# Feed-forward down products from three bf16 pieces of the inner tiles

### What does this kernel compute?

```python
def _quantize(w):
    gamma = jnp.mean(jnp.abs(w))
    return jnp.clip(jnp.round(w / (gamma + EPS)), -1.0, 1.0)
...
x1 = _bitlinear(x, w1)          # 256 -> 704
x2 = _bitlinear(x, w2)          # 256 -> 704
hidden = jax.nn.sigmoid(x1) * x2
return _bitlinear(hidden, w3)   # 704 -> 256
...
h = _layernorm(x, axis=-1) * (1 + cb) + sb
x = x + gb * _L0_ffn_ref(h, ...)
```

### Which lines change?

The hidden tile goes to a two-deep float32 buffer `hf`. ScalarE copies it to bf16 (piece 0), VectorE subtracts that from it (`rest`), ScalarE copies the rest to bf16 (piece 1), and VectorE subtracts again into a third bf16 piece. The down product becomes three bf16 products per tile and chunk against `q3`, the plain ternary w3 in bf16. The gate's row is no longer in the weights: `result` multiplies it into each chunk's sum and then adds the residual. Piece work of tile t-1 is wrapped around tanh and hidden of tile t; that of the last tile stands at the down unit.

```diff
-                pe.wait_ge(f["hid"], p * HT + t + 1)
-                m = pe.matmul(bank_d(p, j)[:, (j * D if p < 3 else 0):(j * D if p < 3 else 0) + D], hid[p % 2][0:rn, t, j * C:(j + 1) * C],
-                              w3f[0:rn, t, :], start=(t == 0), stop=(t == HT - 1))
+                pe.wait_ge(f["piece2"], p * HT + t + 1)
+                for i in range(3):
+                    m = pe.matmul(bank_d(p, j)[:, (j * D if p < 3 else 0):(j * D if p < 3 else 0) + D], hp[p % 2][i][0:rn, t, j * C:(j + 1) * C],
+                                  q3[0:rn, t, :], start=(t == 0 and i == 0), stop=(t == HT - 1 and i == 2))
...
+            def piece(p, t, i):
...
+                act.activation(hp[p % 2][i][0:rn, t, :], hf[0:rn, k % 2, :], ACT.Copy).then_inc(f[("piece0", "piece1")[i]], 1)
+
+            def tanh_pieces(p, t):
+                if t:
+                    piece(p, t - 1, 0)
+                tanh(p, t)
+                if t:
+                    piece(p, t - 1, 1)
...
-            tanh(2, 5)
+            tanh_pieces(2, 5)
+            piece(2, 5, 0)
+            piece(2, 5, 1)
             evac_pair(3)
             for t in range(HT):
-                tanh(3, t)
+                tanh_pieces(3, t)
+            piece(3, 5, 0)
+            piece(3, 5, 1)
...
-                    g3 = gabh.unsqueeze(1).broadcast_to([P, 5, D]) if i == 2 else gabh[0:64, :]
-                    if i == 2:
-                        dve.wait_ge(f["gabh"], 1)
-                    dve.scalar_tensor_tensor(out=wf, in0=wf, scalar=-MAGIC, in1=g3, op0=ALU.add, op1=ALU.mult).then_inc(f["q"], 1)
+                    dve.tensor_scalar(q3[:, 0:5, :] if i == 2 else q3[0:64, 5, :], wf, -MAGIC, None, ALU.add).then_inc(f["q"], 1)
...
+            def rest(p, t):
+                rn, k = HROWS[t], p * HT + t
+                dve.wait_ge(f["piece0"], k + 1)
+                dve.tensor_tensor(hf[0:rn, k % 2, :], hf[0:rn, k % 2, :], hp[p % 2][0][0:rn, t, :], ALU.subtract).then_inc(f["rest"], 1)
+
+            def last_piece(p, t):
+                rn, k = HROWS[t], p * HT + t
+                dve.wait_ge(f["piece1"], k + 1)
+                dve.tensor_tensor(hp[p % 2][2][0:rn, t, :], hf[0:rn, k % 2, :], hp[p % 2][1][0:rn, t, :], ALU.subtract).then_inc(f["piece2"], 1)
+
+            def hidden_pieces(p, t):
+                if t:
+                    rest(p, t - 1)
+                hidden(p, t)
+                if t:
+                    last_piece(p, t - 1)
 
             def result(p, j):
                 c = 2 * p + j
                 dve.wait_ge(f["dn_mm"], c + 1 if p == 3 else 2 * p + 2)
                 col = j * D if p < 3 else 0
-                dve.tensor_tensor(xres[:, c, :], bank_d(p, j)[:, col:col + D], xres[:, c, :], ALU.add).then_inc(f["out"], 1)
+                if c:
+                    dve.wait_ge(f["out"], c)
+                dve.tensor_tensor(dg, bank_d(p, j)[:, col:col + D], gabh, ALU.mult).then_inc(f["gated"], 1)
+                dve.wait_ge(f["gated"], c + 1)
+                dve.tensor_tensor(xres[:, c, :], dg, xres[:, c, :], ALU.add).then_inc(f["out"], 1)
...
-            hidden(2, 5)
+            hidden_pieces(2, 5)
             norm_pair(3)
+            rest(2, 5)
+            last_piece(2, 5)
             split(3)
             result(2, 0)
             result(2, 1)
             for t in range(HT):
-                hidden(3, t)
+                hidden_pieces(3, t)
+            rest(3, 5)
+            last_piece(3, 5)
             result(3, 0)
             result(3, 1)
```

More of the change, by code:

```diff
@@ L232, in build @@
         gabh = acc[:, :, :].rearrange("p a t -> p (a t)")[:, HT * D:HT * D + D]
-        hid = [part("kq", 1, i * HT * D, HT * D).rearrange("p (t n) -> p t n", t=HT) for i in range(2)]
+        hp = [[part("kq", 1, i * HT * D // 2, HT * D // 2).bitcast(BF16).rearrange("p (t n) -> p t n", t=HT) for i in range(3)],
+              [b[:, :, :].rearrange("p a b -> p (a b)")[:, 0:HT * D // 2].bitcast(BF16).rearrange("p (t n) -> p t n", t=HT) for b in (blk, xu, xtu)]]
+        hf = part("kq", 1, 3 * HT * D // 2, 2 * D).rearrange("p (i n) -> p i n", i=2)
+        dg = part("kq", 1, 3 * HT * D // 2 + 2 * D, D)
         gate1 = part("kq", 1, 2 * HT * D, 2 * D).rearrange("p (i n) -> p i n", i=2)
@@ L238, in build @@
         hsp = [part("v", 1, 2 * FH + i * 2 * C, 2 * C).bitcast(BF16).rearrange("p (k n) -> p k n", k=KT) for i in range(3)]
+        q3 = part("v", 1, 2 * FH + 10 * C, HT * D // 2).bitcast(BF16).rearrange("p (t n) -> p t n", t=HT)
         hres = part("v", 1, 2 * FH + 6 * C, 4 * C).rearrange("p (k n) -> p k n", k=KT)
@@ L265, in build @@
             "w1", "w2", "w3", "abs", "gam", "gam_sb", "div", "clip", "rnd", "q", "x1a", "x1", "xn", "t_mm", "hT",
-            "up_mm", "tanh", "hid", "dn_mm", "out", "ztanh", "zt", "nwh", "gabh", "h1", "r1", "h2", "h3")}
+            "up_mm", "tanh", "hid", "dn_mm", "out", "ztanh", "zt", "nwh", "gabh", "h1", "r1", "h2", "h3", "piece0", "rest", "piece1", "piece2", "gated")}
         ident = cst[:, IDENT:IDENT + P]
@@ L760, in tanh @@
                 act.activation(gate1[0:rn, k % 2, :], bank_u(p, t)[0:rn, 0:D], ACT.Tanh, scale=0.5).then_inc(f["tanh"], 1)
+            def piece(p, t, i):
+                rn, k = HROWS[t], p * HT + t
+                if i == 0:
+                    act.wait_ge(f["hid"], k + 1)
+                    if p == 1 and t == 0:
+                        act.wait_ge(inv_step, G * INV)
+                        act.wait_ge(x_stored[0], G * 16)
+                        act.wait_ge(x_stored[1], G * 16)
+                        act.wait_ge(x_stored[2], G * 32)
+                else:
+                    act.wait_ge(f["rest"], k + 1)
+                act.activation(hp[p % 2][i][0:rn, t, :], hf[0:rn, k % 2, :], ACT.Copy).then_inc(f[("piece0", "piece1")[i]], 1)
[5 more added lines that the diff above has]
+                    piece(p, t - 1, 1)
             def ffn(c, name):
@@ L766, in ffn @@
                 elif got and got[1] != "d":
-                    tanh(*got)
+                    tanh_pieces(*got)
+                down_unit = unit(c, name) if name in ("b", "c") else None
+                if down_unit and down_unit[1] == "d":
+                    piece(down_unit[0], HT - 1, 0)
+                    piece(down_unit[0], HT - 1, 1)
             def gates():
@@ L920, in _ @@
                         chunk_step(name, i)
-                    elif name in ("ha", "hb", "c", "d"):
+                    elif name in ("ha", "b", "hb", "c", "d"):
                         ffn(i, name)
@@ L1286, in hidden @@
                     dve.wait_ge(f["dn_mm"], 2 * (p - 1))
-                dve.scalar_tensor_tensor(out=hid[p % 2][0:rn, t, :], in0=gate1[0:rn, k % 2, :], scalar=1.0, in1=bank_u(p, t)[0:rn, D:2 * D],
+                if k >= 2:
+                    dve.wait_ge(f["piece2"], k - 1)
+                dve.scalar_tensor_tensor(out=hf[0:rn, k % 2, :], in0=gate1[0:rn, k % 2, :], scalar=1.0, in1=bank_u(p, t)[0:rn, D:2 * D],
                                          op0=ALU.add, op1=ALU.mult).then_inc(f["hid"], 1)
+            def rest(p, t):
[3 more added lines that the diff above has]
+            def last_piece(p, t):
+                rn, k = HROWS[t], p * HT + t
+                dve.wait_ge(f["piece1"], k + 1)
[6 more added lines that the diff above has]
+                    last_piece(p, t - 1)
             def result(p, j):
@@ L1293, in result @@
                 col = j * D if p < 3 else 0
-                dve.tensor_tensor(xres[:, c, :], bank_d(p, j)[:, col:col + D], xres[:, c, :], ALU.add).then_inc(f["out"], 1)
+                if c:
[3 more added lines that the diff above has]
+                dve.tensor_tensor(xres[:, c, :], dg, xres[:, c, :], ALU.add).then_inc(f["out"], 1)
             def ffn(c, name):
                 got = unit(c, name) if name in ("ha", "hb", "c", "d") else None
+                down_unit = unit(c, name) if name in ("b", "c") else None
+                if down_unit and down_unit[1] == "d":
+                    rest(down_unit[0], HT - 1)
+                    last_piece(down_unit[0], HT - 1)
                 if got and got[1] == "d":
@@ L1303, in ffn @@
                 elif got:
-                    hidden(*got)
+                    hidden_pieces(*got)
                 elif name == "x" and c in (3, 5, 7):
@@ L1359, in _ @@
                         chunk_step(name, i)
-                    elif name in ("x", "q", "ha", "hb", "c", "d"):
+                    elif name in ("x", "q", "ha", "b", "hb", "c", "d"):
                         ffn(i, name)
```

### What does the profiler show before the change?

The page is one execution under the profiler, slowest core; times in us unless marked ns, Lnnn a source line. Parts: engine busy times, 40 slices in busy tenths (PEclk is TensorE's granted clock), DMA queues, the critical chain, the costliest instruction groups (busy, mean ns, idle before and its releaser), DMA issues. The chain is left out here.

```text
span 1260.5 us, 27477 instructions
## 1 busy us (share of the span) xinstructions
PE 1168.2 (93%) x9678; PEld 815.5 (65%) x9742; DVE 975.0 (77%) x2599; ACT 916.7 (73%) x2374; POOL 371.3 (29%) x283
## 2 busy tenths in 40 slices
PE   5866999999999999999999999999999998999998
PEld 4434676666666666666666666666766666666767
DVE  4886789867995799768995799678985799688653
ACT  3857878887788877887788877888787876634321
POOL 0003223332333323333233332323332333333300
PEclk9988999999999999999999999999999999999999
DMA  5204100231004200311004200501013102410000
GB/s 152 58 26 89 22 26 10 67 53 44 6 9 94 60 10 6 86 35 43 9 14 87 58 10 10 94 25 40 10 42 62 35 1 70 85 51 2 9 10 18
DMA packets 131112, 51.60 MB, mean 41 GB/s; under 512 B 103296, under 2 KB 123584, under 8 KB 130976
## 3 DMA queue, kind: packets, MB, share of 16 engines
q1 hardware_dynamic: 130976, 49.83, 17.4%
HBM read 35.99 MB, written 13.83 MB: 40 GB/s over the span
## 5 line engine op out<-in xcount | busy, mean ns | idle before, releaser
L975 POOL TENSOR_TENSOR rho<-msq,half 128x4 f32<-128x4 f32 x64 | 65.7, 1026 | 713.7 <-DVE msq L1206 713.7
L1107 DVE SCALAR_TENSOR_TENSOR acc<-raw,cw,acc 128x1024 f32<-128x1024 f32 x192 | 262.6, 1369 | 3.3 <-ACT acc L816 0.9
L545 PE MATMUL l<-hT,wp 128*128 128x512 f32 x472 | 228.5, 607 | 8.4 <-ACT acc L816 6.0
L545 PEld LDWEIGHTS l<-hT,wp 128*128 128x128 f32 x472 | 86.1, 194 | 71.9 <-issue 65.2
L619 PE MATMUL gb_ps<-wz,hT 128*128 128x512 f32 x256 | 127.0, 618 | 0.0
L971 POOL TENSOR_TENSOR qe<-kq,qe 128x512 f32<-128x512 f32 x64 | 109.8, 1716 | 30.9 <-ACT qe L872 30.9
L696 PE MATMUL p<-wo,ogT 128*128 128x256 f32 x464 | 117.2, 393 | 0.0
L964 POOL TENSOR_TENSOR xm<-xc,cst 128x512 f32<-128x512 f32 x64 | 82.4, 1288 | 81.4 <-DMA xc<-x_scratch 75.0
L964 POOL TENSOR_TENSOR xt<-xtc,cst 128x512 f32<-128x512 f32 x64 | 105.7, 1652 | 0.7 <-DMA xtc<-xt_scratch 0.7
L834 ACT ACTIVATE v<-tr,kabs 128x128 f32<-128x128 f32 x240 | 68.5, 370 | 50.7 <-PE tr L556 50.6
L1158 DVE TENSOR_TENSOR prod<-blk,xu 128x126 f32<-128x126 f32 (+35 forms) x488 | 100.1, 246 | 1.1
(11 more groups left out here) (234 smaller groups left out, 2513.5 us busy)
## 6 DMA issues: line engine op xcount, KB each, us to landing
wp<-wqkvT SPq DMA_DIRECT2D x64, 128.0 KB, 2.2
wz<-wzT SPq DMA_DIRECT2D x8, 512.0 KB, 4.7
nt_scratch<-xtu SPq DMA_DIRECT2D x8, 512.0 KB, 5.0
blk<-nt_scratch SPq DMA_DIRECT2D x8, 512.0 KB, 3.3
wo<-woutT SPq DMA_DIRECT2D x8, 512.0 KB, 3.6
x_scratch<-xu SPq DMA_DIRECT2D x8, 384.0 KB, 5.0
xt_scratch<-xtu SPq DMA_DIRECT2D x8, 384.0 KB, 5.4
xc<-x_scratch SPq DMA_DIRECT2D x8, 384.0 KB, 4.7
```

The lines of the kernel that those rows point to most:

```text
L545: m = pe.matmul(proj_bank(a, hf)[:, :], wp[:, kt, t, :], hT[:, kt, hf * 512:hf * 512 + 512], start=(kt == 0), stop=(kt == KT - 1))
L1107: dve.scalar_tensor_tensor(out=acc[:, a % 2, :], in0=raw[:, a % 2, k:k + S], scalar=cw[:, col, k:k + 1], in1=acc[:, a % 2, :], op0=ALU.mul ...
```

### What were the times without the change?

| | before |
|---|---|
| median of 3 runs | 1260.04 us (1259.5 to 1262.63) |
| the profiled execution: its time, its span | 1262.27 us, 1260.5 us |
| PE busy | 1168.2 us, 93% of the span |
| DVE busy | 975.0 us, 77% |
| ACT busy | 916.7 us, 73% |
| POOL busy | 371.3 us, 29% |
| granted TensorE clock, mean | 0.99 |

### What was expected?

TensorE was taken to bound the stretch where the change acts, a chain of small steps only the tail. Terms -1.0 - 1.7 + 1.2 + 0.4 + 2.4 = +1.3 us gave 1261.3 us, range 1257 to 1265.5.

### Did it help?

Run time went up by 1.0%.

| | before | after |
|---|---|---|
| median | 1261.34 us, 4 runs (1259.5 to 1270.21) | 1275.64 us, 4 runs (1271.26 to 1280.44) |
| ratio after / before | | 1.0101, 95% interval 1.0078 to 1.0125 |
| profiled execution: time, span | 1262.27, 1260.5 us | 1271.26, 1269.5 us |
| PE busy | 1168.2 us | 1169.2 us |
| DVE busy | 975.0 us | 996.6 us |

The change costs about 1%. The ratio is taken over all runs and is not the quotient of the two medians. The median before has a fourth run in it, 1270.21 us, beside the three of the page before. The profiled execution after is the shortest of its four; the other three took 1275.16 to 1280.44 us with a mean granted clock of 0.983 to 0.986 against 0.988. So the two traces show less than the whole loss: their spans differ by 9.0 us, the medians by 14.3.

The account below looks back on a forecast made before the run.

Parts of the forecast that it names:

- The down unit of pair 1: Down products of pair 1, in bf16 instead of float32: about 1.7 us of the pair's 2.0 us saving was to be kept.
- TensorE's saving: All 48 float32 down products replaced by three bf16 products each: 0.17 us saved per product, 8 us in all, 2.0 per pair.
- The first down unit: Down products of pair 0: about 1 us waiting for the last tile's pieces, so 1.0 us kept of 2.0.
- The gate multiply: One per chunk on VectorE; two follow the last products, counted within the tail's +2.4 us.
- The transposes of pair 3: In the tail, behind the down of chunk (2,0), whose last piece follows the normalisation: to start some 2.3 us later.
- the saving of pair 3, its late pieces and its gate multiplies: End of the tail: 1.3 us won before the last up, against four small steps (1.7 us) and two gate multiplies.
- Crowding of VectorE and ScalarE: VectorE takes on about 5 us in the first ups and nearly fills: +1.2 us, plus +0.4 for last-slot subtractions.

### Why was the prediction wrong?

The main cause of the slowdown is that TensorE now waits, at every down unit, for the last of four alternating ScalarE and VectorE steps on the pair's last hidden tile, and that these steps stand behind other work in both queues. In the trace these waits add up to 9.2 us. With all the change's steps kept, but the down products taken from other bf16 data that is ready as early as the hidden tile, the stretch from the slot before the first ups to the end took 3.9 us more than before, instead of 11.4, and the ratio was 1.0016 (0.9999 to 1.0034) instead of 1.0101 (1.0078 to 1.0125).

- Forecast was 1261.3 us, no change within 0.3%; measured 1275.64 against 1261.34 us.
- The down unit of pair 1 was to give 1.7 us. This is the step that failed. I took its last pieces to be made in time, and did not look up where they stand: behind the evacuation and the split of pair 2. TensorE stood still for 3.68 us, and the 15 products that began from 1223.2 to 1226.2 us then ran at half the clock. From the transposes of pair 2 to those of pair 3 the kernel lost 6.3 us; 2.1 of them belong to the transposes of pair 3 (below), most of the other 4.2 to this step, where 1.7 were to be gained. With those four steps moved ahead of the split, the wait was 0.80 us, the clock stayed full, and 4.5 us came back; the ratio fell to 1.0065 (1.0047 to 1.0084). The Trainium skill, page "PSUM — Partial Sum Buffer", section "Engine vs sequencer instructions", says that the queues of ScalarE and VectorE are strict first-in, first-out. This case's timeline agrees: the first subtraction for pair 1's last tile began at 1221.42 us, right behind the split, though both its inputs, the hidden tile and its bf16 copy, were ready by 1219.4 us.
- TensorE's saving was put at 0.17 us per float32 product, 8 us in all. It is about 6: 36 bf16 products took 4.4 us where twelve float32 products had taken 6.0, so 1.6 us in each of three pairs and not 2.0, and about 1.2 in pair 3 (0.33 us for three bf16 products against 0.43 for one in float32, twelve times). Most of it does not reach the end. With the bf16 products alone the stretch was 0.7 us shorter; with the gate multiply left out too, 3.0.
- The first down unit was to give 1.0 us in spite of a wait of about 1. It waited 0.9 us at its start (0.25 before) and 1.5 us for the last piece, and gave nothing; the attention's next products came 1.3 us late. The longer wait at the start, 0.88 us, is there too when the pieces are only added to the kernel before, so it comes with their load.
- The gate multiply was a cost only in the tail. It also holds up the transposes of pair 1, which waited 0.80 us for the result behind it: 1.0 us that the sum had at nothing. With the bf16 products alone these transposes came 0.63 us earlier than before, without the multiply 1.60.
- The transposes of pair 3 were to be held up 2.3 us by the pieces of the last tile of pair 2, behind the normalisation. From the start of the down products of pair 2's first chunk to these transposes it took 2.98 us before and 5.12 after, 2.1 more: the size was right, the mechanism in part. Of the two waits there, 1.37 us was for that tile; the other, 1.34 us, was for the tile before it, which the forecast did not have. With the subtractions of the last tile moved ahead of the normalisation only 0.4 us came back.
- Behind those transposes the saving of pair 3, its late pieces and its gate multiplies were to cancel nearly, +0.1 us; it was +1.8. The products to be saved were put in at 0.50 us, the rate of the long block, though between the ups they had taken 0.43, two in 0.86 us, so eight of them gave about 0.9 and not 1.3 us. And the transposes themselves ran at half the clock, which put the first up 0.5 us later.
- Crowding of VectorE and ScalarE was put at 1.2 us, and 0.4 more in the last slot. In the 28 us of the first ups VectorE took on 1.9 us and not the 5 forecast, in part since only the subtractions of four tiles fell into them (3.4 us) and the passes that make w3 ternary became 0.8 us shorter. With the pieces alone added to the kernel before it was 3.4 us, ratio 1.0032 (1.0019 to 1.0044). It was mis-sized, but is only about a third of the loss.
- The clock was no term of the sum. It fell to 0.50 behind pauses of TensorE, for 3.3 us in the down unit of pair 1 and for about as long from the transposes of pair 3 on; the products there took twice their time, so the first of the two cost by estimate half its length, 1.6 us.

### What carries over to other kernels?

When a product's operand gets a chain of small steps on other engines, price the last tile of each block and not the mean tile: for every consumer, read where its last producer step stands in its own queue, and what stands ahead of it there. A step that may be done early is put where its input is ready, ahead of the next block's work; here that was one line in each of two queues for 4.5 us. And take a saving on the busiest engine as real only up to the next wait: here some 6 us of products became 0.7 to 3.0, since the next chain, or a lower clock behind a pause, took up the rest.

### What did the runs show of the hardware?

Behind the down unit of pair 1 and the first ups of pair 2, TensorE pauses in every one of these kernels for 2.32 us, waiting for a VectorE step. In the kernel before, the clock stayed full behind that pause. With the bf16 products alone it was followed by 3.5 us at 0.53. TensorE had been busy 10.95 of the 11 us ahead of the pause in the first case and 9.44 of 10 in the second. The low clock came in all three kernels whose bf16 down products of pair 1 ran without a wait (0.2 to 1.3 us behind the pause's end), and by estimate it cost about what that down unit had saved. With the pieces made early in the queue, where the down unit had a wait of 0.80 us in it, the same pause left the clock full again, as it did in the changed kernel itself. A pause of 3.68 us was followed by some 0.4 us at the full rate and only then by 3.3 us at half. Which of these things decides, the length of the pause, the work ahead of it or its place in time, is left open: no run changed one of them alone, and each kernel was traced in one execution only.
